# The cross stage's scatters of tokens: four in a row ahead of a split of weights, and one by one between its pieces

### What does this kernel compute?

```python
x = layernorm(x + attn(x))
# cross-attention: 16 heads, two softmaxes each
a1 = softmax(q1 @ k1.T * SCALING); a2 = softmax(q2 @ k2.T * SCALING)
attn_output = (a1 - lam * a2) @ v * (1.0 - LAMBDA_INIT)
x = layernorm(x + (attn_output @ out_proj_weight.T + out_proj_bias))
# experts
scores = x @ gate_w.T
mult1, mult2, idx = sparse_mixer_top2(scores)
for e in range(8):
    w_tok = mult1 * (idx[:, 0] == e) + mult2 * (idx[:, 1] == e)
    out = out + w_tok[:, None] * (silu(x @ w1[e].T) * (x @ w3[e].T)) @ w2[e].T
x = layernorm(x + out)
```

### What was edited?

In turns that split weights, the four scatters leave their place ahead of the split. `scatter` now sends a single indirect DMA, the `at`-th of the turn's four. `split_weights` calls it behind each of its three pieces; the loop of the turn sends what is left behind the split, which is the fourth, or all four where the turn has no split. The numbers, the tokens and the places are the same.

```diff
@@ -910,13 +910,15 @@
                 pool.wait_ge(power_ready, 3)
                 pool.wait_ge(consts_loaded, 16 * consts)
 
-                def scatter(n, b):
-                    wait(pool, slots_ready, n + 1)
-                    for k in range(2):
+                def scatter(n, ready, at):
+
+                    if at < 2 * len(ready):
+                        b, k = ready[at // 2], at % 2
+                        wait(pool, slots_ready, n + 1)
                         pool.indirect_dma_start(routed[:, :], bass.IndirectOffsetOnAxis(ap=slot_i[:, k, b:b + 1], axis=0),
                                                 rows[:, b, :], None).then_inc(scattered, 16)
 
-                def split_weights(b):
+                def split_weights(b, group, ready):
                     wait(pool, ew_loaded, 16 * (b + 1))
                     wait(pool, ew_stored, 16 * b)
                     for i in range(pieces):
@@ -930,6 +932,7 @@
                         wait(pool, ew_hi_ready, n)
                         pool.tensor_tensor(ew_half[:, 1, cols], ew_big[:, cols], ew_half[:, 0, cols],
                                            ALU.subtract).then_inc(ew_ready, 1)
+                        scatter(group, ready, i)
                     wait(pool, ew_ready, pieces * (b + 1))
                     pool.dma_start(w_halves[b], ew_half[:]).then_inc(ew_stored, 16)
 
@@ -951,10 +954,10 @@
                         wait(pool, small_ready, 4 * b + 3)
                         pool.tensor_tensor(small[:, p, 3:4], small[:, p, 2:3], power[:, 2:3], ALU.mult).then_inc(small_ready, 1)
                     n, ready = batches_to_scatter(c)
-                    for b in ready:
-                        scatter(n, b)
                     if on(c + 2):
-                        split_weights(c + 2)
+                        split_weights(c + 2, n, ready)
+                    for at in range(pieces if on(c + 2) else 0, 4):
+                        scatter(n, ready, at)
                 pool.wait_ge(ew_stored, 16 * B)
                 pool.wait_ge(scattered, 32 * B)
```

### What did one profiled run look like?

The page is one execution under the profiler, slowest core; times in us unless marked ns, Lnnn a source line. Parts: engine busy times, 40 slices in busy tenths (PEclk is TensorE's granted clock), DMA queues, the critical chain, the costliest instruction groups (busy, mean ns, idle before and its releaser), DMA issues. The chain is left out here.

```text
span 1828.7 us, 46425 instructions
## 1 busy us (share of the span) xinstructions
PE 1614.8 (88%) x17664; PEld 1221.2 (67%) x17664; DVE 1124.1 (61%) x2617; ACT 904.0 (49%) x2175; POOL 755.2 (41%) x916
## 2 busy tenths in 40 slices
PE   4899999986999998899989989874999999999991
PEld 2677777763666655565655656543888888888881
DVE  4566666655888876678657876644444444545443
ACT  2345444451766655566546655442444444444444
POOL 6343333424765647566475655621211211121112
PEclk9999999995999988899789998786999999999996
DMA  6676677634665444444444544307777767767754
GB/s 175 191 190 185 188 194 193 187 87 123 159 175 145 135 131 112 130 132 131 140 110 122 150 130 132 107 27 271 248 253 244 271 215 276 263 227 254 244 161 170
DMA packets 205509, 318.93 MB, mean 174 GB/s; under 512 B 61000, under 2 KB 174056, under 8 KB 205288
## 3 DMA queue, kind: packets, MB, share of 16 engines
q1 hardware_dynamic: 182696, 248.71, 44.8%
q0 software_dynamic: 21504, 66.19, 11.9%
q10 hardware_dynamic: 1088, 1.07, 0.2%
HBM read 224.52 MB, written 91.03 MB: 173 GB/s over the span
## 5 line engine op out<-in xcount | busy, mean ns | idle before, releaser
L1174 DVE TENSOR_REDUCE cross_mx<-cross_bank_max 112x2 f32<-112x750 f32 x512 | 463.6, 933 | 191.3 <-PE cross_bank_max L1289 156.8
L992 ACT ACTIVATE cross_probs<-cross_bank_score 125x448 f32<-125x448 f32 x768 | 409.3, 543 | 317.8 <-PE cross_bank_score L1279 266.5
L1279 PE MATMUL cross_bank_score<-cqst,ckst 97*125 97x448 f16 x768 | 301.9, 395 | 5.0 <-DMA cqst<-cross_neg_mx 2.3
L1289 PE MATMUL cross_bank_max<-ckst,cqst 96*112 96x375 f16 x1024 | 274.4, 352 | 16.8 <-DVE cross_mx L1174 8.0
L1464 POOL DMA_INDIRECT acc<-experts_y,experts_dest_i x64 | 99.5, 1555 | 441.5 <-ACT experts_y L1501 371.2
L1541 DVE TENSOR_TENSOR experts_hid<-experts_bank_h,experts_gated 128x256 f32<-128x256 f32 (+1 forms) x288 | 113.6, 394 | 261.3 <-ACT experts_gated L1490 257.2
L1573 PE MATMUL experts_bank_h<-experts_x_hi,experts_w_more 128*128 128x256 f16 (+1 forms) x1536 | 234.0, 264 | 0.0
L1305 PE MATMUL cross_bank_out<-cross_probs,cross_val 125*32 125x112 f32 x6144 | 216.1, 277 | 2.8 <-issue 2.8
L1305 PEld LDWEIGHTS cross_bank_out<-cross_probs,cross_val 125*32 125x32 f32 x6144 | 149.4, 115 | 77.4 <-issue 49.5
L1573 PE MATMUL experts_bank_h<-experts_x_lo,experts_w_more 128*128 128x256 f16 (+1 forms) x768 | 196.2, 264 | 0.0
L1289 PEld LDWEIGHTS cross_bank_max<-ckst,cqst 96*112 96x112 f16 x1024 | 136.6, 141 | 84.9 <-DVE cross_mx L1174 39.7
(11 more groups left out here) (241 smaller groups left out, 3154.6 us busy)
## 6 DMA issues: line engine op xcount, KB each, us to landing
experts_w_more<-w_halves SPq DMA_DIRECT2D x24, 3072.0 KB, 12.0
w<-w_halves SPq DMA_DIRECT2D x12, 3072.0 KB, 12.5
cross_ew<-in_experts POOLq DMA_DIRECT2D x32, 768.0 KB, 5.6
w_halves<-cross_ew_half POOLq DMA_DIRECT2D x32, 768.0 KB, 6.8
ckst<-cross_k SPq DMA_DIRECT2D x96, 187.5 KB
cross_v<-front_v SPq DMA_DIRECT2D x24, 531.2 KB
cross_val<-cross_v SPq DMA_DIRECT2D x32, 398.4 KB
front_src<-in_ctx_t SPq DMA_DIRECT2D x24, 500.0 KB, 8.7
```

Source lines behind the costliest of these rows:

```text
L992: nc.scalar.activation(probs[:, e % PROBS], bank_score[e % 2][0:SC, 0:4 * T], ACT.Exp, scale=CROSS_SCALE).then_inc(probs_ready, 1)
L1174: nc.vector.tensor_reduce(mx[:, b % nb, 2 * n:2 * n + 2], bank_max[n % 2][0:T, :, 0:S], AX.X, ALU.max).then_inc(max_read, 1)
L1279: nc.tensor.matmul(bank_score[e % 2][0:SC, 0:pair_w], kst[:, p, g, k * SC:(k + 1) * SC], qst[:, p, g, :], start=True, stop=True).then_inc( ...
L1289: last = nc.tensor.matmul(bank_max[n % 2][0:T, i, 0:S], qst[0:STACK, p, u // 4, (u % 4) * T:(u % 4 + 1) * T], kst[0:STACK, p, u // 4, :], ...
```

### How long did it take before?

| | |
|---|---|
| median of 3 runs | 1829.28 us (1827.8 to 1832.65) |
| profiled execution | 1830.45 us; span of its instructions 1828.7 us |
| mean granted clock of TensorE | 0.930 of full speed |
| busy: TensorE, VectorE, ScalarE, GpSimd | 1614.8, 1124.1, 904.0, 755.2 us |
| data moved | 318.93 MB, mean 174 GB/s |

### What happened to the run time?

The kernel now needs 3.6% less time.

The changed kernel takes 1764.73 us (median of 8 runs, 1756.76 to 1771.69) against 1829.23 of the kernel before (8 runs, 1825.95 to 1832.65): a ratio of 0.9643 with an interval of 0.9617 to 0.9668, faster by 64.5 us. The forecast was 1757, 72 us faster, in a range of 1743 to 1800. The profiled execution took 1766.72 us, its span is 1765.0.

What follows compares the result with a forecast made beforehand. TensorE was taken as the bound, held up in twelve cross-stage turns by scatters issued in a row. 1830.45 - 82 + 9.6 = 1758, less 1.2 for the profiled execution lying above the median: 1757 us, range 1743 to 1800.

Steps and rivals of the forecast that it cites:

- The row goes: Twelve cross-stage turns that scatter and split: spreading the back-to-back scatters removes 82 us, 6.83 per turn.
- A lone scatter: Cost of each separated scatter in TensorE's time: 0.2 us taken, 0.8 per turn, 9.6 in twelve; bounds 0 and 0.92.
- The bound taken from the experts' scatter-adds: Lower bound for one scatter's cost: in the experts stage ScalarE's reads kept their 1.31 us beat behind a scatter-add, so 0.
- The clock stays full: TensorE in the twelve turns: gaps up to 0.92 us leave its clock full, so 3.5 us per turn of slow running go.
- GpSimd's own chain: Split and store with three scatters inside: store issued at 15.2 instead of 11.35 us, all done at 17.8 as before; nothing added.
- rival (a): Cross stage: GpSimd becomes the bound as splits wait for the store's landing; 1763, or 1773 if every turn pays; chance 0.12.
- Rival (b): Twelve turns: a lone scatter delays TensorE like a row member and the clock still falls; 1829 us, chance 0.09.
- Rival (c): Fourth scatter, behind the store, holds TensorE's reports until its data moves: 40 us slower, 1869; chance 0.08.

Runs made afterwards that it cites:

- narrow row: Kernel before, its rows of four moving 4 numbers a token, not 260, full scatters sent behind the last turn; twelve turns 331.98 us against 332.28.
- rows of two and three: Changed kernel with two, or three, scatters in a row at the split's head, the rest behind its third piece; 1770.39 and 1817.80 us, single runs.
- store at the head: Changed kernel with two buffers for the halves, their store issued at the next turn's head, fourth scatter behind that turn's residual bias; 1732.60 us, again 1734.54.
- two buffers: Changed kernel with two buffers for the halves, so no split waits for the store before it; 1769.01 us, twelve turns 267.10.
- delay run: Changed kernel with an idle 1.25 us GpSimd operation in place of each moved scatter, these sent behind the last turn; twelve turns 259.37 us.
- tail apart: Kernel with the store issued at the next turn's head, plus waits on scores meant to separate the scatters of turns 30 and 31; 1733.26 us, ratio 0.947.

### Why was the prediction right, and where it was not?

*The row goes, 82 us:* right. The narrow row and the rows of two and three show the mechanism that was argued, a hold of what TensorE's readers see while scatters are issued back to back, by its gap and by the clock behind it. Whether TensorE's report or the end of its matmul comes late the profile can't say, as it models the ends of matmuls; nor did a run show what in the chip does it.

*A lone scatter, 0.2 us:* it costs nothing that shows. First turns are 20.65 us, and so is nearly every turn with the store at the head. The bound taken from the experts' scatter-adds, 0, was the right one; 9.6 us too many were put down here.

*The clock stays full:* in ten of the twelve turns. The two others have late heads, with gaps of TensorE of 1.81 and 2.04 us. The size of a gap doesn't decide it, as the prediction had taken from the earlier trace rows: gaps of 1.73 and 1.93 us left the clock at 1.00 over their turns, and one of 1.45 was followed by 0.93.

*GpSimd's own chain, "nothing is added":* this step failed. GpSimd itself was not late, but the later store was put at nothing, and it was not nothing. The store was found to be issued at 15.2 in place of 11.35 us from the split's start, and only those were looked for who wait for its landing. That wait came as rival (a) had worked it out, and cost nothing, as the two buffers show. What was not asked is which other transfers are on their way 4 us later in a turn. SyncE's transfer of the maxima is: it meets the store's beginning, and the matmuls that wait for it start 7.4 to 9.0 us after its issue, where it landed after 5.5 to 6.6 in the plain turns of before from 795 us on. TensorE, which had nearly no slack there, waits. This cost 15.4 us in the twelve turns (265.61 - 250.25) and 4.7 in the two behind them: 20 in place of the 9.6 of the sum. Less 2.3 for the routing turn, whose clock had its own luck, that is about the 8 us between 1757 and 1764.73. So it was partly luck that the forecast came this near: 9.6 us put down for scatters that cost nothing stood in for half of a cost that was not seen. Without them it would have been 17 us off. The Trainium skill says, in "DMA: Bandwidth & Descriptors", section "Queues, rings and completion order", that each DMA engine takes turns between the queues that have work for it, a packet at a time. The trace agrees only so far as a small transfer on SyncE's queue lands later while GpSimd's queue moves 768 KB (8.4 us in the delay run); the turns between packets are not seen in it.

*Rival (b)* fell with the first turns, 20.65 us with lone scatters in them. *Rival (c)* too: the fourth scatter is issued just behind the store, and ScalarE read a bank 0.04 us after TensorE's matmul.

### What carries over to other kernels?

Descriptors that GpSimd issues in a row may hold up what another engine reports; put work of GpSimd's own between them, and look in the trace for waits that end on no instruction. When a step is moved later, list every transfer that is on its way at the new time, above all the small ones on which the busiest engine waits, and read their slack. A price found at one place of a pipeline is not the price at another: the same row cost 6.8, 5.5 and 3.0 us a turn. And when an edit is meant to move an instruction, read in the trace where it went before reading its time: in the kernel with the tail apart the scatters stood where they had been.

### What did the runs show of the hardware that was not expected?

The hold doesn't depend on how many bytes are moved: 16 bytes a token gave a wait of 3.78 us, 1040 bytes one of 3.79. It grows with the row, by about 1.2 us of TensorE's time on average for each scatter beyond the first at the head of a turn. In the delay run a transfer of 3.5 KB took 5.9 to 8.4 us to land beside a store of 768 KB issued 0.1 to 1.0 us after it; in the plain turns of the kernel before it took 5.5 to 7.5, mostly beside one issued some 3.2 us ahead of it.
